# Batch 0's first heads stacked on the chip, and the other batches prepared inside the first quads

## The chip, the cores and the metric

The kernel runs on one core of a Trainium2 chip. The metric is device microseconds per execution. Times are written in us; engines are TensorE (PE, its weight loads PEld), VectorE (DVE), ScalarE (ACT), GpSimd (POOL) and SyncE (SP), which issues most transfers.

## What is computed

A decoder layer on x of 4 batches x 256 tokens x 256 columns, float32, in three parts, each adding to x and each after a layer norm:

```
x += attention(layernorm(x))     # 16 heads of 16, biases bq, bk, bv, bo, causal softmax
x += expert_lookup(layernorm(x)) # 4 experts chosen by token id, silu(h W) * (h W) W^T
x += block(layernorm(x))         # rmsnorm, 16 heads of 128, 16 routed experts (top 4) and a shared one
```

Only the first part matters here:

```
q, k, v = split_heads(h @ Wq + bq), split_heads(h @ Wk + bk), split_heads(h @ Wv + bv)
scores  = where(causal, q k^T / sqrt(16), -inf)        # per batch and head, 256 x 256
x      += softmax(scores) v @ Wo + bo
```

## The kernel before

**Heads and quads.** The 16 heads form two chunks of eight (chunk c holds rows c*128 to c*128+127 of q and k). Four heads of a chunk are a quad; the 16 quads (4 batches x 2 chunks x 2) run in order, four to a batch. `quad(n)` gives batch, chunk and half g. A quad has three jobs: JA (heads 0, 1, late queries), JB (heads 2, 3, late queries) and JC (all four, early queries), each with a PSUM bank of its own (`S1`). Step k = 3n + job. In a step each engine does its part in a written-out order: `pe_job` (scores of quad n, transposes of quad n-1, value products of quad n-2 in JA, a fill-in job in JB), `dve_job` (maximum, reciprocal of the step before, eviction of transposes), `act_job` (exponentials, evictions), `pool_job` (normalisation of p with the reciprocal of the step before, other work).

**Precision by halves.** q and k are split into a high part and the rest, both in fp32r (`split1`: a cast into `qk4`, then a subtraction). For quad scores the four parts are stacked along the 128 partitions: `qk1[b % 2]` has in group 0 the queries as high, low, high, and in groups 1 and 2 (one per g) the keys as high, high, low, over 16 rows each, zero elsewhere (`pool_zero1`, 12 pieces of 512 columns). One matmul then gives the sum of three products. Stacking is a change of partitions, and before it goes through memory: `sp_store` writes `qk4` to `staged`, `stack` reads it back, three transfers per group of queries and three per group of keys, so 12 for both chunks of a batch at once (`sp_stack`), or 12 per chunk for batch 0. `s_qs` and `s_ks` count these transfers: quad scores wait for 96 of queries (six transfers) and 48 of keys (three). Buffers: two `qk1` for four batches, so batch 2 waits for the scores of batch 0's quads.

**Opening.** Per batch: VectorE takes statistics of x (`dve_stats1`), GpSimd the power -1/2 (`pool_stats1`), VectorE normalises (`dve_apply1`), TensorE turns h (`pe_turn1`), ScalarE evicts it to hT (`act_hT1`); TensorE projects q and k of a chunk (`pe_qk1`), ScalarE evicts them (`act_qk1`), an engine splits them, SP stores and stacks; TensorE projects v (`pe_v1`), ScalarE evicts it into the zeroed `vb1` (`act_v1`). Before, all of this for batches 0 and 1, h and hT of all batches, and GpSimd's memsets of `vb1` (eight), of the second `qk1` (12) and of `gate` stand ahead of step 0 on every engine. Batches 2 and 3 are projected by fill-in jobs: `F_JOBS` names per quad what stands in its JB step ("qk" b c, "v" b, "wo" b for the output product, "turn" for the next norm); their splits are GpSimd's, a step or two later.

**Queues.** All bulk transfers are issued by SP in one order: x and weights, stores and stacks of batch 0, tokens, stores and stack of batch 1, ctxT (1 MB), gate, four loads of attention weights, stores and stack of batch 2, of batch 3. ScalarE issues the keys of batch 0's chunk 0.

After the last quad follow the expert lookup (`pe_experts`), the second attention (`run3`) and the routed experts; the change does not touch them.

Of the kernel before, what the change touches and what calls it, by code (L numbers as in the profile page):

```python
# [65 lines left out]
def decoder_kernel(nc, x_in, tok_in, ctxT_in, wqT_in, wkT_in, wvT_in, woT_in, vec_in, bo_in, ffn_qk_in, ffn_v_in, ffn_o_in,  # L66
                   gate_in, sh_in, gu_in, wd_in, ln2_in, cst_in, ident_in, tri_in, out):
    with ExitStack() as ctx:
# [268 lines left out]
        S1, PT1, O1, F1 = bank[0:3], bank[3:5], bank[5:7], bank[7]  # L337

# [30 lines left out]
        def quad(n):  # L369
# [3 lines left out]
        F_JOBS = {1: ("qk", 2, 0), 2: ("qk", 2, 1), 3: ("v", 2), 4: ("qk", 3, 0), 5: ("qk", 3, 1), 6: ("wo", 0),  # L373
                  7: ("v", 3), 10: ("wo", 1), 13: ("turn", 0), 14: ("wo", 2), 15: ("turn", 1)}
# [52 lines left out]
        def pe_v1(pe, b):  # L427
            ps = O1[0] if b < 2 else F1
            if b == 1:
                pe.wait_ge(s_ve1, 2)  # L430
# [143 lines left out]
        def sp_stack(sp, b):  # L574
# [101 lines left out]
        def dve_aux1(dve, k):  # L676
# [14 lines left out]
            if n < 3 and job is not JA and n:  # L691
                for step in ((0, 1), (2,), (3,), (4, 5))[2 * n - 2 + (job is JC)]:
# [29 lines left out]
        def pool_job(pool, k):  # L722
# [4 lines left out]
            if job is JC and n < B:  # L727
                pool_bo1(pool, n)
# [5 lines left out]
            pool_later(pool, n, job)  # L734

# [1205 lines left out]
        def _(sp):  # L1941
# [27 lines left out]
            sp.wait_ge(s_init, 4)  # L1969
# [27 lines left out]
        def _(pool):  # L1997
# [3 lines left out]
            pool_zero1(pool, 0, range(0, 7))  # L2001
# [3 lines left out]
            pool_zero1(pool, 0, range(7, PIECES))  # L2005
            for b in range(1, B):
                pool_stats1(pool, b)
            for t in range(NT):
                pool.memset(vb1[:, t, :], 0.0).then_inc(s_vz, 1)
            pool_zero1(pool, 1)  # L2010
            pool.memset(gate[:, :, :], 0.0).then_inc(s_init, 1)
            pool.wait_ge(s_bo, 16)
            pool.wait_ge(n1.h, 2 * B)
            pool.wait_ge(s_const, 16 * 3)
            for k in range(3 * NQ + 1):
                pool_job(pool, k)
# [211 lines left out]
```

## Time and profile before

| | us |
|---|---|
| median of three timed runs | 664.57 |
| lowest, highest | 662.56, 666.07 |
| the profiled execution's own time | 659.52 |
| its span, first to last instruction | 657.7 |

| engine | busy us | share of the span |
|---|---|---|
| TensorE | 605.3 | 92% |
| TensorE weight loads | 530.3 | 81% |
| VectorE | 444.5 | 68% |
| ScalarE | 351.7 | 53% |
| GpSimd | 310.2 | 47% |

Busy time is the union of an engine's instructions; matmuls overlap one another and their ends are modelled. The first quad begins at 25.20 us, the last of the 16 near 109 us; the chain of work that ended last is 73% TensorE over the span, and in the first 120 us it passes through all engines in turn.

### The profile page before, as it was taken

What the parts mean: (1) busy time and instruction counts of PE and PEld (TensorE: products, weight loads), DVE (VectorE), ACT (ScalarE), POOL (GpSimd) and SP (SyncE); (2) the same over time, 40 slices, a digit from 0 to 9 for tenths busy, and PEclk for the clock granted to TensorE, in tenths of its full rate; (3) what the DMA queues carried; (4) which work ended last, traced back from release to release, by engine and by line L of the source; (5) the groups of instructions that cost most, each with busy time, mean ns of one, the idle gap of its engine ahead of it and who ended that gap; (6) DMA issues with size and microseconds to landing.
All of it is one profiled execution on the core that took longest, in us unless ns stands there. A gap on an engine that the chain in (4) does not pass through costs nothing.

```text
span 657.7 us, 13429 instructions
## 1 busy us (share of the span) xinstructions
PE 605.3 (92%) x4071; PEld 530.3 (81%) x4081; DVE 444.5 (68%) x1151; ACT 351.7 (53%) x1120; POOL 310.2 (47%) x397
## 2 busy tenths in 40 slices
PE   7789888999889999999999999988997898888997
PEld 4667667799779999999999999976896787777774
DVE  4695888879667777777777777775895563333424
ACT  2567878544467666665657575655622443333320
POOL 7888887101823433334243433352016676666540
PEclk9799999999999999999999999998999988989999
DMA  5998940130000201010202010224805322223228
GB/s 167 234 120 222 157 50 2 46 105 2 1 0 1 66 1 64 0 64 0 64 0 64 0 64 0 85 86 99 216 23 173 114 82 85 91 85 89 78 68 316
DMA packets 27985, 52.36 MB, mean 80 GB/s; under 512 B 4235, under 2 KB 16011, under 8 KB 27851
## 3 DMA queue, kind: packets, MB, share of 16 engines
q1 hardware_dynamic: 22371, 38.79, 22.7%
q0 software_dynamic: 4512, 12.33, 5.9%
q10 hardware_dynamic: 1056, 0.66, 0.6%
q8 instruction: 25, 0.41, 0.3%
q14 instruction: 21, 0.17, 0.1%
HBM read 39.31 MB, written 12.45 MB: 79 GB/s over the span
## 4 chain that ended last, share of the span: by engine, by line
PE 73%; DVE 8%; POOL 4%; issue 4%; DMA 3%; another core or an unknown queue 3%; ACT 3%; SPq 1%; ACTq 0%; POOLq 0%; DVEq 0%
PE bank L228 47%; PE bank L1671 6%; PE bank L1134 3%; PE bank L1661 2%; PE bank L1219 2%; PE bank L1126 2%; DMA hx<-yb 2%; PE bank L499 2%; POOL p L620 2%; PE bank L1599 2%; PE bank L1642 1%; DMA x<-in 1%; PE bank L515 1%; PE bank L1631 1%
## 5 line engine op out<-in xcount | busy, mean ns | idle before, releaser
L273 POOL TENSOR_TENSOR p_sb<-p_sb,prec 128x256 f32<-128x256 f32 (+1 forms) x128 | 62.2, 507 | 165.7 <-DVE prec L267 165.7
L1886 DVE COPY hx<-bank 88x256 f32<-88x256 f32 x47 | 19.7, 420 | 71.1 <-PE bank L1661 36.9
L610 ACT ACTIVATE p<-bank,nmax 128x256 f32<-128x256 f32 (+1 forms) x128 | 52.5, 424 | 20.1 <-DVE nmax L602 19.5
L620 POOL TENSOR_TENSOR p<-p,rec 128x512 f32<-128x512 f32 x48 | 50.1, 1052 | 16.5 <-DVE rec L615 16.2
L1486 POOL DMA_INDIRECT yb<-hx,dst x47 | 46.6, 991 | 22.2 <-issue 11.3
L228 PE MATMUL bank<-hTh,w3h 128*128 128x512 f32 x128 | 52.8, 413 | 1.9 <-DVE hTl L222 1.9
L228 PE MATMUL bank<-G,xTh 128*128 x188 | 52.1, 360 | 0.0
L1671 PE MATMUL bank<-wd,hx 88*128 x188 | 51.8, 401 | 0.0
L228 PE MATMUL bank<-hTh,w3l 128*128 128x512 f32 x128 | 50.5, 394 | 0.0
L228 PE MATMUL bank<-hTl,w3h 128*128 128x512 f32 x128 | 50.0, 391 | 0.0
L1481 POOL DMA_INDIRECT xg<-x2d,tok x24 | 24.2, 1009 | 47.9 <-DVE sums L1859 31.7
L260 ACT ACTIVATE p_sb<-bank,nmax 128x256 f32<-128x256 f32 x64 | 30.4, 475 | 28.3 <-DVE nmax L253 28.3
L602 DVE TENSOR_REDUCE nmax<-bank 128x2 f32<-128x512 f32 (+1 forms) x48 | 32.7, 682 | 13.2 <-PE bank L485 7.3
L1533 ACT ACTIVATE hx<-bank 128x176 f32<-128x176 f32 x47 | 14.9, 317 | 47.4 <-remote 21.2
L1539 ACT ACTIVATE hx<-bank 128x256 f32<-128x256 f32 x47 | 18.2, 387 | 39.7 <-PE bank L1671 27.2
L228 PE MATMUL bank<-wo3h,ctxTh 128*128 128x256 f32 x128 | 38.0, 297 | 0.0
L228 PE MATMUL bank<-wv3h,hTh 128*128 128x256 f32 x128 | 37.0, 289 | 0.9 <-DVE q3l L1100 0.7
L499 PE MATMUL bank<-ident,p 128*128 128x128 f32 x192 | 30.6, 283 | 6.7 <-POOL p L620 5.7
L1671 PEld LDWEIGHTS bank<-wd,hx 88*128 88x128 f32 x188 | 33.5, 199 | 3.6
L228 PE MATMUL bank<-wo3l,ctxTh 128*128 128x256 f32 x128 | 36.3, 284 | 0.0
L228 PE MATMUL bank<-wo3h,ctxTl 128*128 128x256 f32 x128 | 36.2, 283 | 0.0
L1661 PE MATMUL bank<-ident,hx 128*88 128x128 f32 x94 | 19.0, 284 | 18.2 <-DVE hx L1880 12.2
(262 smaller groups left out, 2103.7 us busy)
## 6 DMA issues: line engine op xcount, KB each, us to landing
Gf<-in SPq DMA_DIRECT2D x16, 352.0 KB, 4.8
qk<-staged SPq DMA_DIRECT2D x36, 128.0 KB, 6.5
staged<-qk SPq DMA_DIRECT2D x8, 512.0 KB, 8.9
w<-in SPq DMA_DIRECT2D x16, 256.0 KB, 3.9
wd<-in SPq DMA_DIRECT2D x1, 2816.0 KB
wv<-in SPq DMA_DIRECT2D x9, 256.0 KB, 4.0
wo<-in SPq DMA_DIRECT2D x9, 256.0 KB, 2.8
hx<-yb SPq DMA_DIRECT2D x2, 1024.0 KB, 10.2
```

Source lines behind the costliest of these rows:

```text
L228: mm = pe.matmul(out, lhs[a], rhs[b], start=(start and i == 0), stop=(stop and i == 2), skip_group_check=check)
L260: act.activation(p_sb[:, k, 0:256], S_PS[k][:, 0:256], ACT.Exp, bias=nmax[:, k, 0:1], accum_out=sums[0]).then_inc(u.ex, 1)
L273: pool.tensor_tensor(p, p, r.to_broadcast(p.shape), ALU.mult).then_inc(u.pn, 1)
L499: mm = pe.transpose(ps[:, (k * job.keys // P + kb) * P:(k * job.keys // P + kb + 1) * P], job.probs(n % 2)[:, k, kb * P:(kb + 1) * P], ide ...
L602: dve.tensor_reduce(nmax1[:, n % 2, job.stats], job.scores(), AX.X, ALU.max, negate=True).then_inc(job.nm, 1)
L610: act.activation(job.probs(n % 2)[:, k, :], job.scores()[:, k, :], ACT.Exp, bias=nmax1[:, n % 2, i:i + 1], accum_out=sums1[:, n % 2, i:i + ...
L620: pool.tensor_tensor(p, p, rec1[:, n % 2, job.stats].unsqueeze(2).to_broadcast(p.shape), ALU.mult)\
L1134: mm = pe.transpose(PT_PS[k][:, i * P:(i + 1) * P], p_sb[:, k, cols], ident[:, :])
L1481: pool.indirect_dma_start(RG[s % RING], None, x2d[:, :], bass.IndirectOffsetOnAxis(ap=tok[:, s:s + 1], axis=0))\
L1486: pool.indirect_dma_start(yb[:, :], bass.IndirectOffsetOnAxis(ap=dst[:, s:s + 1], axis=0), ysb[:, s % 4, :], None)\
L1661: mm = pe.transpose(AT_PS[s % 2][0:DC, c * P:(c + 1) * P], amx[:, s % 2, c * DC:(c + 1) * DC], ident[:, :])
L1671: mm = pe.matmul(YS_PS[s % 2][:, 0:D], aT[:, s % 2, c, :], wd[:, bass.ds(e, 1), c, :].rearrange("p a n -> p (a n)"), start=(c == 0), stop= ...
```

## The change

1. Chunk 0 of batch 0 is no longer stored and reloaded. Four selection matrices are built in `sel`, which lies in the memory of `ctxTl` (free until later): `dve_select` copies the identity's columns into zeroed memory in four copies (two of 256 columns, two of 128), so that column (m, r) picks the 16 rows of one head and puts them where the stack wants them. `pe_stack0` multiplies: per head and for queries or keys, two products (high part, low part) into one PSUM bank; `act_stack0` and `dve_stack0` copy the four banks into `qk1[0]`. GpSimd zeroes 10 pieces of `qk1[0]` and not 12.
2. Chunk 1 of batch 0 is split by GpSimd instead of VectorE, and still stored and reloaded.
3. Everything for batches 1 to 3 that stood ahead of step 0 goes behind steps of the quads: `pe_open`, `act_open`, `dve_open`, `pool_open` are called after each job with the step's number. v of batch 0 too.
4. `F_JOBS` is shifted: v of batch 3 comes in quad 8, q and k of batch 3 in quads 5 and 7, those of batch 2 in 2 and 3. One-hot steps move from quads 1 and 2 to 3 and 4, bias additions from quads 0 to 3 to quads 2 to 5.

```diff
+        sel = ctxTl[:, :, :, :].rearrange("p e q n -> p (e q n)")
+        s_tk = s_st[0][0]
-        F_JOBS = {1: ("qk", 2, 0), 2: ("qk", 2, 1), 3: ("v", 2), 4: ("qk", 3, 0), 5: ("qk", 3, 1), 6: ("wo", 0),
-                  7: ("v", 3), 10: ("wo", 1), 13: ("turn", 0), 14: ("wo", 2), 15: ("turn", 1)}
+        F_JOBS = {2: ("qk", 2, 0), 3: ("qk", 2, 1), 4: ("v", 2), 5: ("qk", 3, 0), 6: ("wo", 0), 7: ("qk", 3, 1),
+                  8: ("v", 3), 10: ("wo", 1), 13: ("turn", 0), 14: ("wo", 2), 15: ("turn", 1)}
...
             load, times = stack_home(b, c)
-            pe.wait_ge(s_qs[load], 96 * times)
             pe.wait_ge(s_ks[load][g], 48 * times)
+            if n == 0:
+                pe.wait_ge(s_qs[load], 24 if job is JA else 72)
+                if job is JB:
+                    pe.wait_ge(s_ks[load][1], 48)
+            else:
+                pe.wait_ge(s_qs[load], 96 * times)
...
+        def dve_select(dve):
+            dve.wait_ge(s_init, 4)
+            heads = ident[:, :].rearrange("p (h d) -> p h d", d=HD1)
+            for x in range(2):
+                for r in range(2):
...
+        def pe_stack0(pe):
+            pe.wait_ge(s_castc, 4)
+            pe.wait_ge(s_q4, 2)
+            for ps, x, pair in ((S1[0], 0, 0), (S1[1], 1, 0), (S1[2], 0, 1), (F1, 1, 1)):
+                for i in range(2):
+                    m = 2 * pair + i
+                    for r in range(2):
+                        mm = pe.matmul(ps[:, i * T:(i + 1) * T], sel_part(x, r)[:, m * P:(m + 1) * P], qk4[:, 0, 2 * x + r, :],
+                                       start=(r == 0), stop=(r == 1), skip_group_check=True)
+                mm.then_inc(s_tk, 4)
+        def act_stack0(act):
+            act.wait_ge(s_kz, PIECES - 2)
+            for pair in range(2):
+                act.wait_ge(s_tk, 4 + 8 * pair)
+                act.activation(qk1[0][:, 0, 2 * pair:2 * pair + 2, :], two(S1[2 * pair][:, :]), ACT.Copy).then_inc(s_qs[0], 24)
+            act.wait_ge(s_tk, 16)
+            for g in range(QUADS):
+                rows = slice(g * (P // QUADS), (g + 1) * (P // QUADS))
+                act.activation(qk1[0][rows, 1 + g, 2:4, :], two(F1[rows, :]), ACT.Copy).then_inc(s_qs[0], 24)
+        def dve_stack0(dve):
+            dve.wait_ge(s_kz, PIECES - 2)
+            dve.wait_ge(s_tk, 8)
+            for g in range(QUADS):
+                rows = slice(g * (P // QUADS), (g + 1) * (P // QUADS))
+                dve.tensor_copy(qk1[0][rows, 1 + g, 0:2, :], two(S1[1][rows, :])).then_inc(s_ks[0][g], 48)
...
-            if job is JC and n < B:
-                pool_bo1(pool, n)
+            if job is JC and 2 <= n < B + 2:
+                pool_bo1(pool, n - 2)
...
+        def pe_open(pe, k):
+            if 1 <= k < B:
+                pe_turn1(pe, k)
+            if k == 2:
+                pe.wait_ge(n1.hT, 2)
+                pe.wait_ge(s_qs[0], 96)
+                pe_qk1(pe, 1, 0)
+            elif k == 4:
+                pe_qk1(pe, 1, 1)
+            elif k == 5:
+                pe.wait_ge(s_w1[2], 16)
+                pe_v1(pe, 0)
+            elif k == 6:
+                pe.wait_ge(s_qe1, 6)
+                pe_v1(pe, 1)
+        def act_open(act, k):
+            if 1 <= k < B:
+                act_hT1(act, k)
+            if k == 3:
+                act_qk1(act, 1, 0)
+            elif k == 5:
+                act_qk1(act, 1, 1)
+                act_v1(act, 0)
+            elif k == 6:
+                act_v1(act, 1)
+        def dve_open(dve, k):
+            if k < B - 1:
+                dve_apply1(dve, k + 1)
+            elif k in (4, 6):
+                dve_split1(dve, 1, k // 2 - 2)
+        def pool_open(pool, k):
+            if k in (1, 8, 9):
+                for t in {1: (2, 3), 8: (4, 5), 9: (6, 7)}[k]:
+                    pool_vzero(pool, t)
+            elif 2 <= k < 8:
+                pool_zero1(pool, 1, range(2 * k - 4, 2 * k - 2))
+            elif k == 10:
+                pool.memset(gate[:, :, :], 0.0).then_inc(s_init, 1)
@@ block.sync @@
-            sp_store(sp, 0, 0)
             sp_store(sp, 0, 1)
-            sp.wait_ge(s_kz, PIECES)
-            sp.wait_ge(s_st[0][0], 16)
-            stack(sp, 0, (0,), range(QUADS))
+            sp.wait_ge(s_kz, PIECES - 2)
@@ block.gpsimd, ahead of step 0 @@
+            pool.memset(sel.bitcast(F32), 0.0).then_inc(s_init, 1)
+            pool_zero1(pool, 0, range(2, 5))
...
+            pool.wait_ge(s_q4, 2)
+            split1(pool, 0, 1)
+            pool_stats1(pool, 3)
+            for t in range(2):
+                pool_vzero(pool, t)
@@ block.vector, ahead of step 0 @@
+            dve_select(dve)
             dve.tensor_copy(identb[:, :], ident[:, :]).then_inc(s_castc, 1)
             dve.tensor_copy(trib[:, :, :], tri[:, :].unsqueeze(1).to_broadcast([P, HQ, P])).then_inc(s_castc, 1)
+            dve_stats1(dve, 1)
+            dve_stats1(dve, 2)
+            dve_split1(dve, 0, 0)
+            dve_stats1(dve, 3)
+            dve_stack0(dve)
             for k in range(3 * NQ):
                 dve_job(dve, k)
+                dve_open(dve, k)
```

## Rows read from the trace of the kernel before

**Rows 1.** Busy time of each engine by stretches: stretch, length, busy (instructions), clock, transfer share, GB/s.
```profile
0.00:25.20 25.20, 18.28 (x79) 12.40 (x79) 12.81 (x33) 7.66 (x17) 21.06 (x47) 1.00 0.65 180
25.20:47.50 22.30, 19.58 (x135) 16.60 (x137) 19.03 (x36) 15.51 (x65) 17.96 (x18) 0.85 0.97 164
27.00:31.00 4.00, 3.00 (x13) 2.49 (x14) 2.05 (x7) 4.00 (x21) 2.94 (x3) 0.50 1.08 276
34.00:47.00 13.00, 11.29 (x98) 9.36 (x98) 11.84 (x22) 8.83 (x37) 11.45 (x10) 1.00 0.99 118
```

**Rows 2.** Order of time, 0 to 26 us: start, us, engine, line, what [idle before].
```profile
1.27 3.29 POOL L588 MEMSET qk<- 128x512 f32 x7
...
5.98 0.73 DVE L395 TENSOR_SCALAR h<-x,mv,rstd 128x256 f32<-128x256 f32 x2 [1.19 <-POOL rstd L390]
...
11.83 0.30 DVE L383 BATCH_NORM_AGGREGATE mv<-st 128x2 f32<-128x6 f32 x2
...
13.52 0.42 DVE L546 CAST qk<-qk 128x512 fp32r<-128x512 f32 x1
...
13.93 1.89 PE L434 MATMUL bank<-wv,hT 128*128 128x256 f32 x8
13.97 0.69 DVE L548 TENSOR_TENSOR qk<-qk 128x512 fp32r<-128x512 f32 x1
14.13 0.60 ACT L411 ACTIVATE hT<-bank 128x512 f32<-128x512 f32 x1 [0.74 <-PE bank L405]
14.44 5.04 POOL L2009 MEMSET vb<- 128x544 f32 x8
14.58 1.18 DVE L546 CAST qk<-qk 128x512 fp32r<-128x512 f32 x1
...
17.01 2.62 DVE L395 TENSOR_SCALAR h<-x,mv,rstd 128x256 f32<-128x256 f32 x4
...
17.42 8.52 SPq L571 DMA_DIRECT2D qk<-staged  x18
...
25.20 0.47 PE L482 MATMUL bank<-qk 128*128 128x256 f32 x2 [2.92 <-ACT hT L411]
```

**Rows 3.** Order of time, TensorE: first scores of quads 3, 4, 5, 8 and 9.
```profile
40.63 0.48 PE L482 MATMUL bank<-qk 128*128 128x256 f32 x2
...
47.46 0.48 PE L482 MATMUL bank<-qk 128*128 128x256 f32 x2
...
54.49 0.48 PE L482 MATMUL bank<-qk 128*128 128x256 f32 x2
...
72.15 0.48 PE L482 MATMUL bank<-qk 128*128 128x256 f32 x2
...
76.69 0.48 PE L482 MATMUL bank<-qk 128*128 128x256 f32 x2
```

**Rows 4.** Stacks' issues; then us to landing of transfers issued at 14.7, 27.0, 38.7, 62.4.
```profile
34.62 5.53 SPq L571 DMA_DIRECT2D qk<-staged  x12
...
58.78 5.53 SPq L571 DMA_DIRECT2D qk<-staged  x12
...
staged<-qk SPq DMA_DIRECT2D x1, 512.0 KB, 2.7
...
staged<-qk SPq DMA_DIRECT2D x1, 512.0 KB, 7.6
...
qk<-staged SPq DMA_DIRECT2D x1, 128.0 KB, 8.0
...
qk<-staged SPq DMA_DIRECT2D x2, 128.0 KB, 8.6
```

**Rows 5.** Chain of waits near 120 us (start, us, what); order of time, GpSimd's second split.
```profile
120.48 1.38 PE bank L228 x6
...
46.49 0.61 POOL L546 CAST qk<-qk 128x512 fp32r<-128x512 f32 x1
47.18 1.27 POOL L548 TENSOR_TENSOR qk<-qk 128x512 fp32r<-128x512 f32 x1
```

More of the change, by code:

```diff
@@ L583, in sp_stack, with sel_part, two @@
             stack(sp, b, range(CH), range(QUADS), range(QUADS))
+        def sel_part(x, r):
+            return sel[:, (2 * x + r) * HQ * P:(2 * x + r + 1) * HQ * P]
+        def dve_select(dve):
[3 more added lines that the diff above has]
+                for r in range(2):
+                    dst = sel_part(x, r).rearrange("p (h a e d) -> p h a e d", a=2, e=2, d=HD1)
+                    if r:
+                        dve.tensor_copy(dst[:, :, x, 1 - x, :], heads).then_inc(s_castc, 1)
+                    else:
+                        dst = dst[:, :, 0, :, :] if x else dst[:, :, :, 0, :]
+                        dve.tensor_copy(dst, heads.unsqueeze(2).to_broadcast([P, HC, 2, HD1])).then_inc(s_castc, 1)
+        def pe_stack0(pe):
[8 more added lines that the diff above has]
+                mm.then_inc(s_tk, 4)
+        def two(a):
+            return a.rearrange("p (m n) -> p m n", m=2)
+        def act_stack0(act):
[13 more added lines that the diff above has]
+                dve.tensor_copy(qk1[0][rows, 1 + g, 0:2, :], two(S1[1][rows, :])).then_inc(s_ks[0][g], 48)
         def pool_zero1(pool, i, pieces=range(PIECES)):
@@ L690, in dve_aux1 @@
                 dve_apply2(dve, done[1])
-            if n < 3 and job is not JA and n:
-                for step in ((0, 1), (2,), (3,), (4, 5))[2 * n - 2 + (job is JC)]:
+            if n in (3, 4) and job is not JA:
+                for step in ((0, 1), (2,), (3,), (4, 5))[2 * n - 6 + (job is JC)]:
                     dve_onehot(dve, step)
@@ L734, in pool_job, with pool_vzero @@
             pool_later(pool, n, job)
+        def pe_open(pe, k):
[36 more added lines that the diff above has]
+                pool.memset(gate[:, :, :], 0.0).then_inc(s_init, 1)
+        def pool_vzero(pool, t):
+            pool.memset(vb1[:, t, :], 0.0).then_inc(s_vz, 1)
         LATER = {6: range(0, 1), 7: range(1, 2), 8: range(2, 3), 9: range(3, 4)}
@@ L2004, in _ @@
             pool.wait_ge(n1.h, 2)
[L2005 to L2011, printed above, removed]
+            pool_zero1(pool, 0, range(5, PIECES))
+            pool_stats1(pool, 1)
+            pool_stats1(pool, 2)
+            pool.wait_ge(s_q4, 2)
[3 more added lines that the diff above has]
+                pool_vzero(pool, t)
             pool.wait_ge(s_bo, 16)
-            pool.wait_ge(n1.h, 2 * B)
-            pool.wait_ge(s_const, 16 * 3)
             for k in range(3 * NQ + 1):
+                if k == 8:
+                    pool.wait_ge(n1.h, 2 * B)
                 pool_job(pool, k)
+                pool_open(pool, k)
             pool_stats2(pool, B - 1)
@@ L2037, in _ @@
             act_qk1(act, 0, 1)
-            act_hT1(act, 1)
-            act_v1(act, 0)
-            act.wait_ge(s_kz, PIECES)
-            act.wait_ge(s_st[0][0], 16)
-            stack(act, 0, (0,), keys=range(QUADS))
-            act_qk1(act, 1, 0)
-            act_qk1(act, 1, 1)
-            act_hT1(act, 2)
-            act_hT1(act, 3)
-            act_v1(act, 1)
+            act_stack0(act)
             for k in range(3 * NQ + 1):
                 act_job(act, k)
+                act_open(act, k)
             act_experts(act)
```

37 lines of the change are left out of this document (8 added, 29 removed).

## The prediction

> **What bounds the kernel now.** The profiled execution took 659.52 us, of which the span is 657.7; 1.8 lies around it. The median of the three timed runs is 664.57, 5.05 above that execution. I work the change out on the execution and carry the difference over to the median.
>
> I read the busy time by stretches first [rows 1]. In the first 25.2 us TensorE is busy 18.3, ScalarE 7.7, VectorE 12.8, GpSimd 21.1. Then come 16 quads. From 25.2 to 47.5 TensorE is busy 19.6 of 22.3 us, so there is less than 3 us of idle TensorE for new work to slip into. Next, the opening in order of time [rows 2]: chunk 0 of batch 0 is split from 13.52 to 14.66 (13.97 + 0.69) and stored; 18 small transfers on SP's queue reload it and chunk 1 stacked, issued from 17.42 to 25.9, while ScalarE stands behind GpSimd's eight memsets (14.44 to 19.5) and issues six more. The first scores start at 25.20, after 2.92 us of idle TensorE. The first quad is late by the store, the reload and the preparation of batches 1 to 3.
>
> Third, the starts of the first scores of quads 3, 4, 5, 8 and 9 [rows 3]: 40.63, 47.46, 54.49, 72.15, 76.69. A quad without a fill-in job takes 4.5 us (8 to 9); the three between 54.49 and 72.15, each with a fill, 5.9 each; quads 3 and 4, where GpSimd has splits and bias additions, 6.8 and 7.0. A fill thus costs about 1.3 us of the path, not its 1.9 (eight rows of v [rows 2]).
>
> Fourth, the transfers [rows 4]. A batch is loaded stacked by 12 transfers on one queue. For batch 1 they start at 34.62, when its second store has landed. The ninth (six of queries, three of keys: what quad 4 waits for) is issued at 38.7 and lands 8.0 later, at 46.7, 12.1 after the start; quad 4 starts at 47.46. For batch 2: start 58.78, ninth issued about 62.4, landed 71.0, 12.2 after the start; quad 8 starts at 72.15. **At quad 4 and at quad 8 the kernel runs within about 1 us of its own store and reload.** On that I rest the forecast.
>
> **The change, part by part.**
>
> *Selection.* Removed: one store, six transfers of SP's queue and six of ScalarE's. Added: a memset of 2048 columns, four VectorE copies that build the matrices, 16 matmuls, four ScalarE and two VectorE evictions. The memset is four times a row of 0.47 (3.29/7), 1.9 us; with three pieces instead of seven ahead of the first statistics GpSimd is free at the same time as before, 4.6. The four copies are not in the trace. The nearest rows are casts of 128x512, 0.42 alone and 1.18 beside memsets, so 0.2 to 1.2 each; I take 0.3, as they are a quarter to half that size, 1.2 in all, in VectorE's idle time behind 6.7. The dear end, 4.8, pushes the split by about 2.
>
> The split of chunk 0 waits behind the statistics of batch 2, which end at 12.13: it runs 12.1 to 13.3. For the matmul the nearest row is six of 512 columns in 1.38 [rows 5], 0.23 each and 0.12 for 256 columns; the bound above is 0.24, that at half clock. So 16 take 1.9 (3.8), with 0.2 of latency, and the banks are full at 14.0, 14.5, 15.0 and 15.4. An eviction is 0.60 on ScalarE and 0.69 on VectorE [rows 2]: VectorE's first ends at 15.25, ScalarE's four at 14.7, 15.7, 16.3 and 16.9. First scores at 15.4 instead of 25.20, **9.8 us earlier**; with both dear ends, 19.
>
> *What goes into the quads in return.* TensorE: three turns of a batch (0.6), two projections of q and k and two of v (up to 1.9), some 9.2 us by their starts. ScalarE: three evictions of hT at 0.60, two pairs of qk and two of v, about 4.9. VectorE: six normalisations and two splits. GpSimd: 18 memsets, about 10 us (0.63 for each of vb, at least 0.47 for the others [rows 2]), and the split of chunk 1, 1.9 [rows 5]. GpSimd was busy 18.0 us from 25.2 to 47.5 [rows 1]; from 15.4, with 10 more, it would be through at 43.4 and alone does not hold up quad 4. The order is written out, so I follow it with those durations:
>
> - Quad 0: maximum of the first scores 16.0 to 16.7, exponentials from 16.95. VectorE then normalises batch 1 beside memsets: such a pair took 0.73 alone and 1.31 beside them (2.62 for two pairs) [rows 2], so it ends at 18.05, the second maximum at 18.75, its exponentials at 19.75, and hT of batch 1, queued behind them, at 20.35. Projection (1, 0), behind the turn of batch 2: 20.85 to 22.6.
> - Quad 1: scores from 22.6, exponentials to 24.8. The second transposes of quad 0 wait for hT of batch 3, which stands on ScalarE behind those exponentials and one eviction: 26.0. Then projection (1, 1) to 28.3, the last scores and transposes to 29.4, v of batch 0 to 31.1.
> - The eviction of (1, 1) is queued behind the four exponentials of quad 1 (30.0 to 31.4) and ends at 32.25; its split stands on VectorE behind the maximum of quad 2 and ends at 33.9. Store from 34.0.
> - Quad 2 starts at 31.1, quad 3 at 39.6 (40.63 before), since v of batch 1 and a fill stand in quad 2. On TensorE's side quad 4 could start at 45.5 to 46.4.
>
> Of 9.8 us at the start 1.0 is left at quad 3: the moved TensorE work comes back nearly at full length.
>
> *The reload is late next.* The second store of batch 1 was issued at 27.0 and landed 7.6 later; now it is issued at 34.0, with the tokens and batch 0 out of its way. Bounds: 2.7, as the very first store, and 7.6. I take 2.7, as nothing is left in front of it: 36.7. The same 12.1 gives 48.8, quad 4 at 48.9 against 47.46, **1.4 later**. Behind TensorE's wait stand VectorE's maximum, then the reciprocal and normalisation of quad 3's last job.
>
> *From quad 4 on.* GpSimd catches up in that wait, so I give quad 4 5.9 and not 7.0, and 5.9 to the next three: 72.5. But the transfer engines are busy without a gap (0.99 from 34 to 47 [rows 1]), so a stack that begins 2.1 later lets batch 2's stores land 2.1 later: 60.9 for 58.78, the ninth at 73.1, quad 8 at 73.2, **1.1 later**. The v job of batch 3 now stands in quad 8, which had none: **1.3 later** again, with a split on GpSimd beside it. Bias additions and one-hot steps are only moved, under scores of quads with the same slack; without that cover the four additions would be 1.3 each.
>
> Sum: +1.1 +1.3 = **+2.4 us** at quad 9, and nothing behind gives it back. Execution 661.9, median **666.9**.
>
> *A rule of the Trainium skill here.* The slowed casts and normalisations [rows 2] are what "SBUF — State Buffer", section "Who interferes with whom", states: a VectorE copy or tensor_scalar in a two-port mode and a GpSimd instruction exclude one another for the whole instruction. It speaks against moving memsets under the quads. By it each of six normalisations and two casts can stand behind one memset, up to 4 us in all; by the row it is 0.3 for each normalisation, as in the list above. The trace agrees: the cast went from 0.42 to 1.18.
>
> **Rivals.**
>
> *A: the moved work is mostly hidden* (faster). Packed without gaps from 15.4, TensorE needs for quads 0 to 3 the 19.6 of before, less 2.4 for the half clock (mean 0.85 of it over the stretch, 0.50 from 27 to 31 [rows 1]), less one fill of 1.8, plus 9.2: quad 4 at 40.0. Half way from there to my 45.9 is 43, about 4.5 to 5 earlier than before. For it: the quads before contain waits for GpSimd. Against it: the store that releases quad 4 is the last link of an ordered list and would have to be issued by 28. With quads 4 and 8 5 earlier and +1.3 in quad 8: 660.8.
>
> *B: the clock falls* (slower). Before, after 2.92 us of idle TensorE the clock stood at 0.50 from 27 to 31, the 1.2 GHz level. Now TensorE works some 2.9 of the 4.9 us behind 15.4. If the clock falls there, the turn, projection and scores up to 24 double: +3, less the 1 us in which TensorE waits for hT anyway. The store, quad 4 and quad 8 come 2 later: 668.9. Against it: no single gap is as long as that one. It decides from a gap near 2.9.
>
> *C: quad 8's extra job is covered* by the waits in it: +1.1, 665.7. *D: the early start does not come*, copies and matmuls at their dear ends: first scores at 19, the store 3.5 later, 670.4.
>
> **Chances.** Forecast 0.40, A 0.22, B 0.15, C 0.17, D 0.06. About 0.5% is what a measurement of this kernel tells from no change: 661.2 to 667.9. The forecast is near its upper edge, and a quarter of its chance lies beyond. Faster 0.22, same 0.46, slower 0.32. The range 660.5 to 670.5 takes in A to D; only part of a slow landing (4.9 more) is left out. The likeliest case's own range is 664.5 to 669.5.
>
> **What would show it.** First scores near 15.4; quad 3 near 39.6; batch 1's second store issued near 34; TensorE idle ahead of quad 4 until the ninth transfer lands near 48.8; quad 8 near 73.2; clock 1.00 from 15 to 30. I am wrong if that store is issued before 30 or quad 4 starts before 45.

## The result: 5.3 us slower, first scores 11 us earlier

The changed kernel takes 668.96 us (median of 21 runs, 664.52 to 675.32), the kernel before 663.70 in the same series (21 runs, 659.66 to 667.09). The ratio is **1.0076, 95% interval 1.0055 to 1.0096**. The two longest of the changed kernel's runs, 675.11 and 675.32, were in a slower state and are not in the ratio. The forecast was 666.9 from 664.57, that is +2.4; measured are +5.3 by the medians and +5.0 by the ratio. The time lies inside the range, but the forecast lay inside the 0.5% that the prediction counts as no change, and the kernel is slower by 0.8%.

The profiled execution took 669.05 (span 667.2) against 659.52 (657.7). That difference of 9.5 is not the effect of the change: in before's profile 548.4 us pass from the start of the last quad (109.34) to the end, in after's 552.1, and no edit touches that part. The starts of the quads measure the edit itself, and they agree with the timed medians: the last quad starts 5.7 us later (each start is read from one profiled execution).

| start of quad | 0 | 1 | 2 | 3 | 4 | 5 | 8 | 9 | 15 |
|---|---|---|---|---|---|---|---|---|---|
| before [rows 3] | 25.20 | 27.84 | 34.78 | 40.63 | 47.46 | 54.49 | 72.15 | 76.69 | 109.34 |
| after | 14.44 | 21.69 | 30.11 | 38.40 | 49.34 | 57.66 | 76.90 | 82.70 | 115.06 |
| difference | -10.8 | -6.2 | -4.7 | -2.2 | +1.9 | +3.2 | +4.8 | +6.0 | +5.7 |

TensorE of the changed kernel in order of time (start, us, engine, line, operation, [idle before <- what ended it]); L614 are the selection products, L487 the scores, L407 turns of h, L434 value projections, L504 transposes:

```profile
12.34 2.12 PE L614 MATMUL bank<-qk,ctxTl 128*128 128x256 f32 x16 [0.59 <-DVE qk L553]
14.44 0.47 PE L487 MATMUL bank<-qk 128*128 128x256 f32 x2
...
19.87 0.44 PE L407 MATMUL bank<-ident,h 128*128 128x128 f32 x2 [1.51 <-DVE h L397]
...
25.31 0.63 PE L504 MATMUL bank<-ident,p 128*128 128x128 f32 x4 [1.29 <-ACT hT L413]
...
38.40 0.48 PE L487 MATMUL bank<-qk 128*128 128x256 f32 x2
...
49.34 0.80 PE L487 MATMUL bank<-qk 128*128 128x256 f32 x2 [4.85 <-DMA qk<-staged]
...
54.28 2.55 PE L434 MATMUL bank<-wv,hT 128*128 128x256 f32 x8
...
57.66 0.48 PE L487 MATMUL bank<-qk 128*128 128x256 f32 x2
...
76.90 0.48 PE L487 MATMUL bank<-qk 128*128 128x256 f32 x2
...
82.70 0.48 PE L487 MATMUL bank<-qk 128*128 128x256 f32 x2
...
115.06 0.48 PE L487 MATMUL bank<-qk 128*128 128x256 f32 x2
```

Quad 4 waits 4.85 us for its reload, and then the same two score products take 0.80 instead of 0.48, the value projection 2.55 instead of 1.89. The busy time by stretches shows why (stretch, length, busy of PE, PEld, DVE, ACT, POOL with instructions, granted clock, transfer share, GB/s); it answers to [rows 1]:

```profile
14.40:30.10 15.70, 11.54 (x70) 9.63 (x71) 12.49 (x22) 10.56 (x39) 12.22 (x18) 1.00 0.43 146
43.90:49.30 5.40, 0.59 (x5) 0.35 (x3) 3.72 (x6) 2.24 (x10) 5.32 (x7) 0.95 1.14 134
49.30:57.70 8.40, 8.29 (x47) 6.53 (x48) 3.31 (x7) 2.53 (x9) 5.60 (x6) 0.62 1.09 308
```

From 49.3 to 57.7 TensorE is busy 8.29 of 8.4 us at a mean clock of 0.62. By single microseconds the clock is 0.50 (the 1.2 GHz level) from 49 to 55, with 0.89 in the one before and 0.69 in the one behind, so nearly 7 us in all. In 43.9 to 49.3 TensorE works 0.59 us and GpSimd almost all the time (5.32 of 5.40). The queue that reloads, SP's, in order of time; then the longest wait ahead of that stack (what the queue waited for, us in total, times, longest); then the landing of the second store of batch 1 (size, us from issue), which answers to [rows 4]:

```profile
18.36 5.49 SPq L576 DMA_DIRECT2D qk<-staged  x12
...
28.22 5.51 SPq L560 DMA_DIRECT2D staged<-qk  x2
38.06 5.52 SPq L576 DMA_DIRECT2D qk<-staged  x12
```

```profile
SPq L584 <- POOL qk L641: 4.3, 1, 4.3
```

```profile
staged<-qk SPq DMA_DIRECT2D x1, 512.0 KB, 2.6
```

The second store of batch 1 is issued at 33.4 and lands 2.6 later, at 36.0. Its stack starts only at 38.06: SP waits for GpSimd's zeroing of the buffer (L641), whose last pair ends at 37.98. GpSimd in order of time:

```profile
31.71 1.13 POOL L673 TENSOR_TENSOR p<-p,rec 128x512 f32<-128x512 f32 x1 [0.56 <-DVE rec L668]
32.78 0.98 POOL L641 MEMSET qk<- 128x512 f32 x2
36.01 1.04 POOL L673 TENSOR_TENSOR p<-p,rec 128x512 f32<-128x512 f32 x1 [2.25 <-DVE rec L668]
36.99 0.99 POOL L641 MEMSET qk<- 128x512 f32 x2
...
42.37 1.04 POOL L673 TENSOR_TENSOR p<-p,rec 128x512 f32<-128x512 f32 x1
43.36 1.07 POOL L551 CAST qk<-qk 128x512 fp32r<-128x512 f32 x1
44.51 1.59 POOL L553 TENSOR_TENSOR qk<-qk 128x512 fp32r<-128x512 f32 x1
46.04 1.04 POOL L834 MEMSET vb<- 128x544 f32 x2
47.04 1.47 POOL L673 TENSOR_TENSOR p<-p,rec 128x512 f32<-128x512 f32 x1
```

The memsets are cheap, but each pair stands behind a normalisation, and that one waits for its quad. The last pair comes 3.2 us after the one before it.

### The profile page after: what moved, and what is told of

Its sections match the earlier page's. It is cut to its first block, busy times and chain, and to the rows that moved or that the text cites. A ratio compares the mean times of both kernels' runs of the same rounds, so it can differ in the third digit from the quotient of the medians.

```text
span 667.2 us, 13461 instructions
## 1 busy us (share of the span) xinstructions
PE 610.6 (92%) x4087; PEld 534.2 (80%) x4097; DVE 447.5 (67%) x1155; ACT 354.5 (53%) x1124; POOL 312.5 (47%) x398
## 4 chain that ended last, share of the span: by engine, by line
PE 68%; DVE 11%; another core or an unknown queue 5%; DMA 4%; ACT 4%; issue 3%; POOL 3%; SPq 1%; ACTq 0%; POOLq 0%; DVEq 0%
PE bank L228 46%; PE bank L1771 5%; PE bank L1234 3%; PE bank L1319 2%; PE bank L1226 2%; DMA hx<-yb 2%; PE bank L1761 2%; DVE nmax L655 1%; POOL p L673 1%; ACT p L663 1%; DMA qk<-staged 1%; PE bank L1742 1%; PE bank L504 1%; PE bank L1699 1%
## 5 line engine op out<-in xcount | busy, mean ns | idle before, releaser
L673 POOL TENSOR_TENSOR p<-p,rec 128x512 f32<-128x512 f32 x48 | 50.5, 1058 | 21.2 <-DVE rec L668 20.8
L228 PE MATMUL bank<-hTl,w3h 128*128 128x512 f32 x128 | 50.5, 394 | 0.0
L504 PE MATMUL bank<-ident,p 128*128 128x128 f32 x192 | 30.4, 282 | 5.9 <-POOL p L673 3.0
```

Source lines behind the costliest of these rows:

```text
L228: mm = pe.matmul(out, lhs[a], rhs[b], start=(start and i == 0), stop=(stop and i == 2), skip_group_check=check)
L504: mm = pe.transpose(ps[:, (k * job.keys // P + kb) * P:(k * job.keys // P + kb + 1) * P], job.probs(n % 2)[:, k, kb * P:(kb + 1) * P], ide ...
L673: pool.tensor_tensor(p, p, rec1[:, n % 2, job.stats].unsqueeze(2).to_broadcast(p.shape), ALU.mult)\
```

## The experiments

Theory 1: the loss is the reload ahead of quad 4 and the clock that falls behind it. Theory 2: the moved work fills GpSimd, and the reload only hides that. Theory 3 came up later: VectorE's one-hot steps. Each run's time is given as a ratio to the kernel before on the same chip, with its 95% interval. The start of the last quad stands beside it, since it leaves out what follows, which the edits are not aimed at and which takes 548.4 us (before) to 557.3 us (b_fill) in the profiles. A start is read from one execution: after, x_chunk, x_warm and x_zero, which are alike up to there, have their first scores between 14.44 and 15.17, so differences under about 1 us prove nothing alone. The diffs are shortened to the lines that matter.

**sel_only.** The kernel before, with only the selection products in place of the store and reload of chunk 0.

```diff
-            sp_store(sp, 0, 0)
-            stack(sp, 0, (0,), range(QUADS))      # and the keys, on ScalarE's queue
+            pe_stack0(pe); act_stack0(act); dve_stack0(dve)
```

> The selection alone: chunk 0 of batch 0 is stacked on the chip, but all preparation of the other batches, the fill-in jobs, bias additions and one-hot steps stay where they were in the kernel before, ahead of step 0 or in their old quads. The first scores could start near 21.5, but GpSimd's 20 memsets (11.7 us) now begin near 16.6, behind its split of chunk 1, and end near 28.4, where they ended at 26.0 before and the first normalisation began at 28.06. So I expect the first normalisation at 28.4 and no gain: ratio 0.998 to 1.002. If GpSimd is not what holds the first quads, the early scores and the earlier store of batch 1 give 3 us: ratio 0.995.

First scores at 23.99 instead of 25.20, the last quad at 108.82, 0.5 earlier. The timed runs spread from 659.2 to 673.9 us and give no verdict. The selection alone does no harm that the quads show, and brings next to nothing: the first normalisation begins only at 27.32, behind GpSimd's memsets, 28.06 before. An early start thus needs the preparation moved, and the loss must come with that.

**b_fill.** The kernel before with after's table of fills: quads 1 and 4 to 7 shift by one, v of batch 3 in quad 8.

```diff
-F_JOBS = {1: ("qk", 2, 0), ... 6: ("wo", 0), 7: ("v", 3), ...}
+F_JOBS = {2: ("qk", 2, 0), ... 7: ("qk", 3, 1), 8: ("v", 3), ...}
```

> The kernel before with the shifted fill-in table alone (quads 2 to 8 instead of 1 to 7; nothing else). My sum had 1.3 us for v of batch 3 in quad 8, which had no fill. Quad 1 loses its fill, which ran at half clock: quad 2 starts near 32.5 instead of 34.78; quads 2 to 7 keep one fill each; quad 8 takes 5.8 instead of 4.5. Last quad within 1 us of 109.34, ratio 0.998 to 1.001. If a fill costs nothing in quad 8, the last quad is 2 us earlier.

Ratio 1.0042 (1.0014 to 1.0070). Quad 8 starts at 72.39 and takes 5.81 instead of 4.54: +1.3, as forecast. Quad 2 comes 1.7 earlier, but quad 4 again at 47.35. The last quad is at 110.58, 1.2 later. The ratio missed what was expected (0.998 to 1.001): it says 2.8 us, of which the quads show 1.2.

**x_chunk.** After, with batch 1 stored and stacked chunk by chunk, so that quad 4 waits for the first chunk alone.

```diff
-            for c in range(CH): sp_store(sp, 1, c)
-            sp_stack(sp, 1)
+            for c in range(CH):
+                sp_store(sp, 1, c)
+                sp.wait_ge(s_st[1][c], 16)
+                sp.wait_ge(s_kz, PIECES - 2 + (c + 1) * PIECES // 2)
+                stack(sp, 1, (c,), range(QUADS), range(QUADS))
```

> The changed kernel, with batch 1 loaded stacked in two parts: chunk 0 (12 transfers of 64 KB) as soon as its own store has landed, chunk 1 (12 more) behind the second store; the zeroing pieces that chunk 0 needs come first. Quads 4 and 5 then no longer wait for the split, store and load of chunk 1. Theory 1 (the late reload holds quad 4, and the idle of 4.85 us ahead of it halves the clock): quad 4 starts near 44.7 instead of 49.34, the clock stays at 1.00, quad 5 starts near 51.5 instead of 57.66, and of these 6 us at least 5 last to the end: ratio to the kernel before 0.998 to 1.001 (1.0076 for the change). Theory 2 (the loss is the moved work in the quads itself: memsets, normalisations and splits beside the scores): quad 4 starts earlier, but quads 4 to 8 are longer by about as much, and at most 2 us are left: ratio 1.005 or more.

Ratio 1.0066 (1.0028 to 1.0105). Quad 4 starts at 44.31, as expected, 5.0 earlier. Quad 5 starts at 56.57 where 51.5 was expected, and the last quad gains only 1.1. TensorE in order of time:

```profile
44.31 0.48 PE L487 MATMUL bank<-qk 128*128 128x256 f32 x2
...
48.59 1.11 PE L504 MATMUL bank<-ident,p 128*128 128x128 f32 x4 [3.68 <-POOL p L673]
...
56.57 0.48 PE L487 MATMUL bank<-qk 128*128 128x256 f32 x2
```

The wait has changed its owner: 3.68 us for a normalisation that stood in GpSimd's list behind another, a split (1.08 + 1.59) and a pair of memsets. The transposes then take 1.11 for 0.60, at half clock again (0.50 from 48 to 55).

**x_warm.** After, with 20 products of zeros ahead of quad 4's wait, which nothing reads.

```diff
+                if job is JA:                     # n == 4
+                    pe_zeros(pe, 20, S1[0])
```

> The changed kernel, with 20 matmuls on zeros (512 columns, into the bank of quad 4's first scores, before they are written) in TensorE's wait for the reload ahead of quad 4. Nothing else moves. Theory 1 says that 2.4 us of quad 4's 8.3 are the clock at 0.50: quad 4 still starts at 49.3, the clock stays at 1.00, quad 5 starts near 55.3 instead of 57.66, and the run is about 2.4 us shorter: ratio near 1.004. Theory 2 has GpSimd and VectorE as quad 4's limit, so the clock costs nothing: ratio stays at 1.0076.

Ratio 1.0063 (1.0029 to 1.0096), where 1.004 was expected. TensorE, with the products of zeros (L1781) and the first scores of quads 4 and 5:

```profile
45.22 4.26 PE L1781 MATMUL bank<-zb 128*128 128x512 bf16 x19
...
50.36 0.50 PE L491 MATMUL bank<-qk 128*128 128x256 f32 x2 [0.88 <-DMA qk<-staged]
...
55.75 0.48 PE L491 MATMUL bank<-qk 128*128 128x256 f32 x2
```

The clock is 1.00 from 40 to 60 and quad 4 takes 5.39 (50.36 to 55.75) instead of 8.32: **the fallen clock was worth 2.9 us there**. The last quad gains 1.7, as this execution reached quad 4 1.0 later. In it the clock fell in the opening, where my rival B had it, but behind waits of 1.26 us at most (columns as above):

```profile
16.00:17.00 1.00, 0.20 (x2) 0.01 (x1) 1.00 (x2) 0.94 (x4) 1.00 (x3) 1.00 0.82 332
17.00:18.00 1.00, 0.54 (x5) 0.42 (x5) 1.00 (x3) 0.21 (x2) 0.26 (x1) 0.99 0.48 193
18.00:19.00 1.00, 1.00 (x6) 1.00 (x6) 1.00 (x4) 0.64 (x3) 0.46 (x1) 0.50 0.00 0
```

**x_zero.** After, with the zeroing of the second buffer begun one step earlier and finished two steps earlier; one pair of memsets of `vb1` goes behind it, to step 6.

```diff
-            elif 2 <= k < 8:  pool_zero1(pool, 1, range(2 * k - 4, 2 * k - 2))
+            elif 1 <= k < 6:  pool_zero1(pool, 1, range((0, 2, 4, 7, 10, 12)[k - 1], (0, 2, 4, 7, 10, 12)[k]))
```

> The changed kernel, with GpSimd's zeroing of the second stack buffer done two steps earlier (steps 1 to 5 instead of 2 to 7; two memsets of the v buffer go to step 6). In the changed kernel SP waited for these memsets until 38.0, though the second store of batch 1 had landed at 36. Theory 1: batch 1's load starts near 36.2 instead of 38.06, quad 4 near 47.5 instead of 49.34, after 3 us of idle TensorE; 2 us shorter if the clock still falls there (ratio 1.0045), 4 if it does not (1.0015). Theory 2: the memsets cost the same in any step, ratio 1.007 to 1.008.

Ratio 1.0092 (1.0060 to 1.0125): a miss. The stack starts at 38.25, as the splits and stores came 1.7 later (first store 29.90). In this execution too the opening clock fell (0.50 from 18 to 21), and quad 1 came 0.75 later; how much of the rest is the memsets ahead of normalisations, this run does not tell. The last quad is at 115.17. That order within GpSimd's list bought nothing.

**x_pool.** After, with GpSimd's list eased at quads 3 and 4 alone: a split two jobs later, one pair of memsets (to step 19) and the gate's out of it.

```diff
-            if k in (1, 8, 9):       # vb tiles 6, 7 at 9
+            if k in (1, 8, 19):
-            if job is JA and done and done[0] == "qk":
+            if job is (JC if n == 3 else JA) and done and done[0] == "qk":
```

> The changed kernel with GpSimd's list eased ahead of quad 4 and nothing else: its split of (2, 0) goes one normalisation later than the two it stood in front of (last job of quad 3 instead of first), two memsets of the v buffer go to step 19, the gate's memset to the opening. Theory 1a: two gates stand side by side at quad 4 of the changed kernel, the reload (49.3) and GpSimd's normalisation for the first transposes of quad 3 (48.5, seen when the reload was split). Easing one alone does nothing: quad 4 at 49.3, quad 5 at 57.7, last quad at 115, ratio 1.006 to 1.009. If GpSimd were the gate, quad 5 would come 3 us earlier or more.

Ratio 1.0134 (1.0072 to 1.0196, from three runs only). Quad 4 at 48.75, behind 5.08 us of waiting for the reload, quad 5 at 56.59, the last at 114.96: no gain. Quads 5 to 7 come 1.0 earlier; in quad 7 (7.5 for 6.6) that is lost again, as the memsets of step 19 stand ahead of a normalisation that TensorE then waits 1.21 for. **x_both** has this edit and that of x_chunk.

> Both gates of quad 4 removed: batch 1 loaded in two parts by chunk, and GpSimd's list eased as described for the run with GpSimd alone. Theory 1a (either of them alone is enough to stop TensorE for about 4 us and halve its clock): quad 4 near 44.3, its first transposes at 45, clock 1.00 through 60, quad 5 near 50.5, last quad near 109 instead of 115.06, ratio 0.998 to 1.001. Theory 2 (the moved work as a whole fills the engines): less than 2 of these 6 us, last quad at 113 or later, ratio 1.005 or more.

Ratio 1.0095 (1.0060 to 1.0130). Quad 4 at 44.49 and quad 5 at 52.95: quad 4 takes 8.5 though the clock is 1.00, with waits of 1.46 and 1.28. Quad 6 comes at 63.75, behind a quad 5 of 10.8 us, and the clock is 0.50 from 55 to 62. TensorE, VectorE, GpSimd, in order of time:

```profile
55.88 1.12 PE L504 MATMUL bank<-ident,p 128*128 128x128 f32 x4 [2.33 <-POOL p L673]
...
53.84 2.54 DVE L997 TENSOR_TENSOR onehot<-onehot 128x1024 bf16<-128x1024 bf16 x2
...
52.43 0.61 POOL L551 CAST qk<-qk 128x512 fp32r<-128x512 f32 x1
53.11 1.27 POOL L553 TENSOR_TENSOR qk<-qk 128x512 fp32r<-128x512 f32 x1
54.34 2.93 POOL L673 TENSOR_TENSOR p<-p,rec 128x512 f32<-128x512 f32 x2
```

Two normalisations that take 1.04 each elsewhere take 2.93 beside two one-hot subtractions. The last quad is at 115.28, the memsets of step 19 included (quad 7 takes 7.5 here too). Theory 1 falls as the whole cause: with both gates gone the loss is back in quads 4 and 5, the fallen clock with it.

**sel_late.** sel_only, with the memsets of value tiles 4 to 7 in the quads and the gate's earlier in the opening.

```diff
-            for t in range(NT):      # ahead of the quads
+            for t in range(4):
+                if k in (5, 16):     # within them: 4, 5 and 6, 7
```

> The selection with the opening kept ahead of step 0, as in the run of the selection alone, but four of the eight memsets of the v buffer (those of batches 2 and 3) go behind steps 5 and 16 and the gate's to the first idle time of GpSimd. In the selection alone GpSimd's memsets ended at 27.3 and its first normalisation followed at once; now it starts near 25. Theory: GpSimd's list is what holds the first quads there, so all quads come 2 us earlier than with the selection alone (last one near 106.7 instead of 108.82; 109.34 before), ratio 0.995 to 0.997. If something else is next in line (the half clock, projections), at most 0.5 us.

Ratio 1.0043 (1.0008 to 1.0077), where 0.995 to 0.997 was expected. Quad 2 comes 1.8 earlier than in sel_only (32.54), quad 4 2.5 later (49.48), the last quad 1.3 later (110.16). TensorE and VectorE, then the same place in the kernel before, TensorE, VectorE and GpSimd:

```profile
42.83 0.66 PE L504 MATMUL bank<-ident,p 128*128 128x128 f32 x4 [2.79 <-POOL p L673]
...
40.69 2.63 DVE L997 TENSOR_TENSOR onehot<-onehot 128x1024 bf16<-128x1024 bf16 x2
```

```profile
42.48 0.66 PE L499 MATMUL bank<-ident,p 128*128 128x128 f32 x4 [1.24 <-POOL p L620]
...
41.74 2.67 DVE L897 TENSOR_TENSOR onehot<-onehot 128x1024 bf16<-128x1024 bf16 x2
...
41.39 2.48 POOL L620 TENSOR_TENSOR p<-p,rec 128x512 f32<-128x512 f32 x2
```

The same pair of subtractions, the same pair of normalisations (2.93 again, from 41.29), one pair of memsets ahead of them. The kernel before has this meeting too, in its quad 3, and waits 1.24 where sel_late waits 2.79: there the clock stays at 1.00, here it is 0.72 from 44 to 50, and quad 3 takes 10.05 for 6.83. So a loss of this kind needs no reload; two GpSimd multiplications behind a full list are enough.

**x_idle.** After, with 16 of the 18 memsets done in the opening by engines that stand idle there.

```diff
+            dve_zero1(dve, range(7))              # VectorE, ahead of its first statistics
+            act_zero1(act, range(7, 10))          # ScalarE, from zb, ahead of its first eviction
+            act_zero1(act, range(10, 12)); act_vzero(act, t)   # t = 4 .. 7, between the next ones
-            elif 2 <= k < 8: pool_zero1(pool, 1, range(2 * k - 4, 2 * k - 2))
```

> The kernel after, with 16 of the 18 memsets taken out of GpSimd's list in the quads: the twelve of the second buffer of stacked heads and the four of value tiles 4 to 7. VectorE does seven of them before its first statistics (it was idle to 3.9 us), ScalarE the other nine, as copies of zeros, before and between its first evictions (it was idle from 4.1 to 5.9, 6.1 to 7.4 and 8.0 to 10.0). GpSimd's list in the quads is 8.1 us shorter. Theory 2 (what is lost is GpSimd's time: the moved memsets displace its normalisations, and these hold the transposes): quad 3 starts near 37.5 instead of 38.4, the stack of batch 1 starts as its second store has landed, at 35 to 36 instead of 38.06, quad 4 at 46.5 to 47.3 instead of 49.34 and after an idle time of 2 to 3 us, quad 5 by 54.5; the last quad starts at 111 to 112 instead of 115.06, median 665 to 667, about the kernel before. Theory 1 (the reload alone): quad 4 is 2.1 earlier and so is the last quad, 113, and quads 0 to 3 do not move. If neither is right, the last quad stays at 115 as in the run with earlier zeroing. The price would be a later opening: first scores at 15.5 instead of 14.44 if the nine copies of ScalarE (0.6 each) stand ahead of the first eviction.

Ratio 1.0049 (1.0019 to 1.0079). ScalarE, VectorE and TensorE:

```profile
4.06 1.67 ACT L839 ACTIVATE qk<-zb 128x512 fp32r<-128x512 bf16 x3
...
0.92 3.73 DVE L835 MEMSET qk<- 128x512 f32 x7 [0.92 <-PEq L2316]
...
47.37 0.50 PE L487 MATMUL bank<-qk 128*128 128x256 f32 x2 [3.22 <-DMA qk<-staged]
```

The stack starts at 35.71 instead of 38.06, quad 4 at 47.37, the last quad at 111.91: 3.2 of the 5.7 us are back, for 0.6 at the first scores (15.04). The clock still falls behind the wait of 3.22, but is back by 52 (0.50 from 49 to 51), which is part of the gain. One expectation of theory 2 missed: quads 1 to 3 start only 0.4 earlier, so the memsets set little of their pace. They wait for turned h: 1.28 for ScalarE's eviction, 0.40 and 0.54 for VectorE's normalisation.

**x_idlec.** x_idle with the chunked stack of x_chunk.

> The same, with batch 1 also stored and stacked chunk by chunk, so that neither the zeroing nor the whole batch stands ahead of quad 4. Theory 2: no idle time of over 1.5 us ahead of quad 4 or 5, the clock stays at 1.00 from 40 to 60, quad 4 starts near 43.5 and quad 5 near 50.5, the last quad near 108.5 to 110, that is as before or up to 1 us earlier, median 662.5 to 664.5. Theory 1 alone (reload, and the stall behind it is something else than GpSimd's memsets): quad 4 at 44, but quad 5 again at 53 to 56 and the last quad at 113 to 115.

Ratio 1.0026 (0.9998 to 1.0054). Quad 4 at 43.91 as expected, but quad 5 at 53.44 for 50.5, the last at 110.86 for 108.5 to 110. VectorE and ScalarE show the third gate:

```profile
42.86 1.65 DVE L1001 TENSOR_SCALAR onehot<-tid 128x1024 bf16<-128x1024 int32 x1
44.43 1.52 DVE L1003 TENSOR_SCALAR onehot<-tid 128x1024 bf16<-128x1024 int32 x1
45.88 0.68 DVE L653 TENSOR_REDUCE nmax<-bank 128x4 f32<-128x512 f32 x1
...
46.59 0.37 ACT L661 ACTIVATE p<-bank,nmax 128x128 f32<-128x128 f32 x1 [3.44 <-DVE nmax L653]
```

The scores were there at 43.7; their maximum stands behind two one-hot steps of 1.6 each, beside GpSimd. The clock is 0.50 again from 48 to 51, although TensorE's waits were only 0.95 and 1.31.

**x_spread.** x_idlec, and the one-hot steps one by one where VectorE waits for scores behind a fill.

```diff
-            if n in (3, 4) and job is not JA:
-                for step in ((0, 1), (2,), (3,), (4, 5))[2 * n - 6 + (job is JC)]:
-                    dve_onehot(dve, step)
+            if job is JB and n in ONEHOT:         # {4: 0, 5: 1, 7: 2, 8: 3, 10: 4, 13: 5}
+                dve_onehot(dve, ONEHOT[n])
```

> The run with idle engines zeroing and the chunked stack, and one more edit: the six one-hot steps of VectorE (128x1024, 0.68 alone, up to 1.65 each beside GpSimd's multiplications) no longer stand two by two behind the second and third evictions of quads 3 and 4, but one by one behind the second eviction of quads 4, 5, 7, 8, 10 and 13, where VectorE waits 1.4 to 1.8 us for scores that stand behind a fill. In the run without this edit the last maximum of quad 3 was taken at 45.88, 2.2 us after its scores, behind 3.17 us of one-hot steps; ScalarE waited 3.44 us for it and TensorE twice, 0.95 and 1.31, and quad 4 took 9.5 us at a clock of 0.90. Theory 3 (one-hot steps on VectorE are the third gate, behind the reload and GpSimd's list): quad 4 starts at 43.9 as there, takes 6 to 7 us, quad 5 starts at 50 to 51 with the clock at 1.00 from 40 to 60, and all later quads are 2.5 to 3.5 earlier than there, the last at 107.5 to 108.5 against 110.86 there and 109.34 in the kernel before; median 662 to 664. Theory 2 alone (GpSimd has no time left in quads 3 to 7, whatever VectorE does; it was busy 9.4 of 10 us from 40 to 50): quad 5 moves to 52 at best, the last quad stays at 110 or later.

Ratio 1.0025 (1.0000 to 1.0050), the same as x_idlec's: the timed runs show no gain, and what follows rests on the quads. Quad 4 takes 6.1, quad 5 starts at 50.06 with the clock at 1.00 from 12 to 70, and quads 5 to 14 are 3.0 to 3.4 earlier than in x_idlec, the clock's fall there included: theory 3 holds beside theory 2. Ahead of the last quad 0.9 is lost again, to the step in quad 13; it starts at 108.62.

**x_best.** x_spread, with that step in quad 14 and the bias additions of batches 2 and 3 in quads 10 and 14.

```diff
-ONEHOT = {..., 10: 4, 13: 5}      # bias additions in quads 2, 3, 4, 5
+ONEHOT = {..., 10: 4, 14: 5}      # BO = (2, 3, 10, 14)
```

> The run with spread one-hot steps, and two edits that take the last waits read in it. First, the last one-hot subtraction stands in quad 14 and not in quad 13: there it took 0.94 ahead of the maximum of the last scores (102.64), TensorE then waited 1.35, and the stretch from quad 14 to quad 15 was 6.85 where it is 5.95 in the run without the spread. Second, GpSimd adds the output bias of batches 2 and 3 (1.28 each) in quads 10 and 14, where it is idle 1.8 to 3.2 us, and not in quads 4 and 5, where it is busy 9.84 of 10 us and TensorE waited 0.49 and 1.30 for its normalisations. If GpSimd's list is what holds quads 4 to 7 now: quad 4 at 44.0, quad 5 at 49.3 to 50.0, quad 6 at 56.0 instead of 56.95, quad 14 at 101.0, the last quad at 106.7 to 107.3, that is 2.0 to 2.6 earlier than the kernel before and 8 earlier than the kernel after; median 2 us under that of before, ratio 0.997. If GpSimd is not what holds them: quad 6 stays at 56.9, only the 0.9 of quad 14 comes, the last quad at 107.7, ratio 0.998 to 1.002.

660.88 us, **ratio 0.9959 (0.9930 to 0.9989): faster than the kernel before**, by 0.4%, which is less than the 0.5% that the prediction counts as no change, and clearly under the changed kernel's 1.0076. The last quad is at 108.29, 1.05 before that of the kernel before, where 2.0 to 2.6 was expected. Rows of GpSimd, TensorE and VectorE say where that went:

```profile
88.58 1.28 POOL L725 TENSOR_TENSOR x<-x,bo 128x512 f32<-128x512 f32 x1
...
92.14 0.66 PE L504 MATMUL bank<-ident,p 128*128 128x128 f32 x4 [1.28 <-POOL p L671]
...
17.60 2.80 DVE L397 TENSOR_SCALAR h<-x,mv,rstd 128x256 f32<-128x256 f32 x2
```

The moved addition costs its own 1.28 in quad 11 (5.66 instead of 4.46), and from quad 4 to quad 6 it gains only 0.2. The opening lost 0.9, as one pair of normalisations took 2.80 where x_spread's took a microsecond less. The stretch from quad 14 to 15 is 5.94, as expected, and quad 13 takes 4.53 for 5.57. The ratio moved by 0.66% from x_spread, the start of the last quad by 0.3 us; the rest of that difference I can't explain from the traces. What the interval supports is that all edits together recover the loss and a little more.

## Why the prediction was right and where it was wrong

Differences at the last quad and timed ratios go together over all runs, from +5.7 and 1.0076 down to -1.05 and 0.9959, with a scatter of up to 3.3 us (x_pool). The pieces below overlap, since a wait also costs the clock behind it, and do not add up to the loss.

*First scores.* 14.44 where 15.4 was forecast. The split of chunk 0 was through at 12.2 and not 13.3, since the statistics ahead of it ended at 11.1, where in the kernel before they ended at 12.13 [rows 2]. The selection copies took 0.29 and 0.22, nearest to my 0.3; the 16 products 2.12 (1.9 + 0.2). The dear end of 0.24 a product was not a half clock, as I wrote: both rows that give it, 0.47 for two and 1.89 for eight, stand at clock 1.00. Rival D is out with this.

*Gain given back by quad 3.* The mechanism held: the moved products come back at nearly full length. Quad 2 at 30.11 (31.1), quad 3 at 38.40 (39.6), the second store issued at 33.4 (34.0), landed 2.6 later (2.7). Not one missed by over 1.2 us. The clock was 1.00 from 14.4 to 30.1.

*Start of quad 4: two errors that nearly cancel.* I let the stack start with the store's landing; it did not, because of the zeroing, 2.1 later, and I had counted GpSimd's list by its sum ("through at 43.4, does not hold up quad 4") and not by the place of each item. From its start to the landing of the ninth transfer it then took 11.2 and not 12.1. So 49.34 came for 48.9.

*Quad 4 takes 5.9: the step that failed.* It took 8.32. I reasoned that GpSimd catches up in the wait, which it did (TensorE is busy 8.29 of the 8.4 us), and forgot what I had read myself in [rows 1], that the clock stood at 0.50 after 2.92 us of idle TensorE. I also took that fall for four microseconds, from 27 to 31, which was only the stretch of that row: by single microseconds it is 0.50 from 26 to 32, with 0.87 before and 0.71 behind, and the row's mean of 0.85 over 22.3 us says the same, 6.7 us. I forecast an idle time of about 3 at quad 4 and used that row only for the opening. The idle time was 4.85, the clock 0.50 for nearly 7 us, and x_warm puts 2.9 on it. Of the 3.3 us between forecast (+2.4) and the last quad's start (+5.7) this is the largest part, 2.4.

*Quads 5 to 7.* 19.2 where three times 5.9 was forecast, +1.5. About half of it is in quad 5 (6.63 for 5.86 before), which holds the pair of one-hot subtractions:

```profile
58.77 2.84 DVE L997 TENSOR_TENSOR onehot<-onehot 128x1024 bf16<-128x1024 bf16 x2
```

I had costed the one-hot steps at nothing, "under scores of quads with the same slack". The cover that I named did not exist: in the kernel before quad 3 takes 6.8 with that pair in it and TensorE waits 1.24 beside it, which my rows did not show. x_spread shows that the place of the steps costs up to 3 us when the reload no longer stands ahead of them. The rest is in quad 7 (6.57 for 6.00), where TensorE waits 0.52 and 0.23 for normalisations, and in quad 6 (+0.2); no run takes these apart.

*Quad 8.* The extra job costs 1.3, in after (5.80 for 4.54) and alone (b_fill). That batch 2's reload gates quad 8 was wrong: quad 8 started at 76.90 and not at 73.2, and in quad 7 TensorE's longest waits were 0.52 and 0.23, for normalisations, and none was for a transfer.

*The rivals.* A (mostly hidden) was wrong by its own sign: the store left at 33.4 and not by 28. B (the clock falls in the opening) did not happen in after's profile but did in those of x_warm and x_zero. It was put in the wrong place: the fall that cost most came at quad 4. That its 668.9 is so near the measured 668.96 is luck. Nor does a fall need "a gap near 2.9": in x_warm's opening the longest wait shortly ahead of it was 1.26. C is out, by b_fill.

*Contention.* The rule of the Trainium skill, "SBUF — State Buffer", section "Who interferes with whom", was weighed for six normalisations only, at 0.3 each by the row. Here a pair of VectorE normalisations took 2.80 beside GpSimd, and the one-hot steps 1.65 for 0.68: the traces agree with the rule, and more steps fall under it than I had listed.

What stays open: the share of the quads' extra time that is this contention and the share that is mere order in GpSimd's list. No run took the contention away alone, and the kernel before has it too (2.67 and 2.48 at 41 to 44). Nor did a run make the reload itself shorter.

## What to carry to other kernels

When work is moved from an idle opening into a full steady phase, place it item by item in each engine's ordered list and ask at each item who waits behind it; a sum of busy time shows no gate. Behind the first gate stands the next: reload, GpSimd's list and VectorE's steps each had to go before the kernel before was passed. When a forecast has the busiest engine wait, ask also what its clock will be behind the wait. The preparation that costs least is the one that an idle engine does in the opening itself: memsets that were GpSimd's fitted into idle VectorE and ScalarE, and gave back 3.2 us at the last quad for 0.6 at the first scores.

## What the runs showed of the hardware

- The clock fell also without a long gap. In x_idlec the waits in quad 4 were 0.95 and 1.31 us and it stood at 0.50 from 48 to 51, after a stretch from 44 to 47 in which TensorE was busy 0.51, 0.54 and 0.12 of each microsecond.
- GpSimd slows too: two multiplications of 1.04 took 2.93 beside two VectorE subtractions, in two kernels alike (x_both, sel_late), and 2.48 in the kernel before.
- A 128x512 clear took 0.53 a piece on VectorE (3.73 for seven), 0.56 on ScalarE as a copy of zeros (1.67 for three), and 0.49 on GpSimd (0.99 for two): in this form no engine is the cheap one, only the idle one.
